# Layer 0 attention: keys transposed three pairs ahead, a pair's values in one group, projections inside the last pair, weights split after the norm

## The edit

Keys are transposed three pairs ahead of their use, at the end of a pair, where they were transposed two pairs ahead in its second half. The three groups of value matmuls of a pair stand together with one semaphore. The first eviction of the odd head goes from ScalarE to VectorE. The inversions are in three pieces. In the last pair, projections of earlier pairs are put between the transposes. GpSimd splits the weights after the second norm, where two of the splits ran beside it. Left out below are the list of semaphore names and the matching edits of waits.

```diff
--- before.py
+++ after.py
@@ -398,16 +398,20 @@
             return ps[:, 2 * n:2 * n + 2, :].rearrange("p a n -> p (a n)")
 
 
-        uses = [("q", 0), ("k", 0), ("q", 1), ("k", 1)]
+        uses = [("q", 0), ("k", 0), ("q", 1), ("k", 1), ("k", 2)]
         for g in range(PAIRS):
             uses += [("a", 2 * g), ("b", 2 * g)]
             if g + 2 < PAIRS:
                 uses.append(("q", g + 2))
-            uses += [("c", 2 * g), ("a", 2 * g + 1), ("b", 2 * g + 1)]
-            if g + 2 < PAIRS:
-                uses.append(("k", g + 2))
-            uses.append(("c", 2 * g + 1))
-        taken = {"q": "q_out", "k": "k_out", "a": "pt_a", "b": "pt_b", "c": "pt_c"}
+            uses += [("c", 2 * g), ("a", 2 * g + 1), ("b", 2 * g + 1), ("c", 2 * g + 1)]
+            if g + 3 < PAIRS:
+                uses.append(("k", g + 3))
+
+        def taken(kind, index):
+
+            if kind == "a":
+                return s[("pt_even", "pt_odd")[index % 2]], index // 2 + 1
+            return s[{"q": "q_out", "k": "k_out", "b": "pt_b", "c": "pt_c"}[kind]], index + 1
 
         def ring(kind, index):
...
@@ -466,7 +470,7 @@
                 def normalize(g):
 
                     for i in range(NT):
-                        pool.wait_ge(s["rs_ready"], 2 * g + (2 if i == NT - 1 else 1))
+                        pool.wait_ge(s["rs_ready"], 3 * g + max(i, 1))
                         for e in range(2):
                             last = pool.tensor_scalar(prob[:, g % 2, e, i, 0:keys(i)], prob[:, g % 2, e, i, 0:keys(i)],
...
@@ -486,8 +490,10 @@
                 step(pool.affine_select(out=k.ident[:], in_=k.ident[:], compare_op=ALU.is_equal, fill=0.0, base=0,
                                         pattern=[[1, P]], channel_multiplier=-1))
                 layernorm_pool(k, pool)
+                layernorm_pool(k, pool, NT, 1)
+
+                pool.wait_ge(k.z_ready, k.n_ln + 2)
                 low(0)
-                layernorm_pool(k, pool, NT, 1)
                 low(1)
                 low(2)
                 pool.memset(nvz[:], 0.0).then_inc(s["nv_zero"], 1)
@@ -503,11 +509,12 @@
                 unit_keys(2)
                 normalize(0)
                 gather_nulls(0)
+                unit_keys(3)
                 for g in range(PAIRS - 1):
                     if g + 2 < PAIRS:
                         pair_bias(g + 2)
-                    if g + 3 < PAIRS:
-                        unit_keys(g + 3)
+                    if g + 4 < PAIRS:
+                        unit_keys(g + 4)
 
                     pool.wait_ge(s["ptr_c"], 2 * g)
                     normalize(g + 1)
...
@@ -597,24 +604,23 @@
                     prepare_k(g)
                 for i in range(NT):
                     exp(0, i)
+                prepare_k(2)
                 for g in range(PAIRS):
-                    more, later = g + 1 < PAIRS, g + 2 < PAIRS
+                    more = g + 1 < PAIRS
                     if more:
                         exp(g + 1, 0)
                     evacuate(2 * g)
                     if more:
                         exp(g + 1, 1)
-                    if later:
+                    if g + 2 < PAIRS:
                         prepare_q(g + 2)
                     if more:
                         exp(g + 1, 2)
-                    evacuate(2 * g + 1)
+                        exp(g + 1, 3)
                     if g:
                         output(g - 1)
-                    if more:
-                        exp(g + 1, 3)
-                    if later:
-                        prepare_k(g + 2)
+                    if g + 3 < PAIRS:
+                        prepare_k(g + 3)
                 act.wait_ge(s["pn_done"], 1)
                 act.activation(pn[:], ps[0:H0 * NULLS, 1, :], ACT.Copy).then_inc(s["pn_out"], 1)
...
@@ -699,8 +705,9 @@
                     v.wait_ge(s["ptr_" + "abc"[n]], h + 1)
                     if h >= 4:
 
-                        v.wait_ge(s["pv_" + "abc"[n]], h // 2 - 1)
-                    v.tensor_copy(pt[h % 4][:, START[n]:START[n + 1]], ps[:, ring("abc"[n], h), 0:WIDTH[n]]).then_inc(s["pt_" + "abc"[n]], 1)
+                        v.wait_ge(s["pv"], h // 2 - 1)
+                    v.tensor_copy(pt[h % 4][:, START[n]:START[n + 1]],
+                                  ps[:, ring("abc"[n], h), 0:WIDTH[n]]).then_inc(s[("pt_odd", "pt_b", "pt_c")[n]], 1)
 
                 v.wait_ge(s["nw_done"], 1)
                 v.tensor_copy(nw[:], ps[0:H0 * NULLS, OB, 0:D]).then_inc(s["nw_out"], 1)
@@ -708,25 +715,29 @@
                     score(0, i)
                     if i == NT - 2:
                         unit_queries(2)
-                invert(0, 0, NT - 1)
-                invert(0, NT - 1, NT)
+                invert(0, 0, 2)
+                invert(0, 2, 3)
+                invert(0, 3, 4)
                 for g in range(PAIRS):
                     more = g + 1 < PAIRS
                     if more:
                         score(g + 1, 0)
                         score(g + 1, 1)
+                        score(g + 1, 2)
                     evacuate(2 * g, 1)
                     if more:
-                        score(g + 1, 2)
+                        invert(g + 1, 0, 2)
                     evacuate(2 * g, 2)
                     if more:
-                        invert(g + 1, 0, NT - 1)
                         score(g + 1, 3)
-                    evacuate(2 * g + 1, 1)
+                    evacuate(2 * g + 1, 0)
+                    if more:
+                        invert(g + 1, 2, 3)
                     if g + 3 < PAIRS:
                         unit_queries(g + 3)
+                    evacuate(2 * g + 1, 1)
                     if more:
-                        invert(g + 1, NT - 1, NT)
+                        invert(g + 1, 3, 4)
                     evacuate(2 * g + 1, 2)
                 v.wait_ge(s["y_tok"], 1)
                 v.tensor_tensor(k.x[:], k.x[:], k.bank(YB).rearrange("p (t d) -> p t d", d=D), ALU.add)
...
@@ -825,22 +835,26 @@
                             at += P
                     last.then_inc(s["ptr_" + "abc"[n]], 1)
 
-                def values(g, n):
-
-                    pe.wait_ge(s["pt_" + "abc"[n]], 2 * g + 2)
-                    if n == 0 and g:
+                def values(g):
+
+                    pe.wait_ge(s["pt_even"], g + 1)
+                    pe.wait_ge(s["pt_odd"], g + 1)
+                    if g:
 
                         pe.wait_ge(s["o_out"], g)
-                    if n == 0 and g == 0:
+                    else:
                         pe.wait_ge(s["nw_out"], 1)
-                    at = START[n]
-                    for kt in GROUPS[n]:
-                        width = S - kt * P
-                        for e in range(2):
-                            last = pe.matmul(ps[e * HD0:(e + 1) * HD0, OB, kt * P:S], vv[:, kt, (2 * g + e) * HD0:(2 * g + e + 1) * HD0],
-                                             pt[2 * (g % 2) + e][:, at:at + width], start=(kt == 0), stop=(kt == NT - 1), skip_group_check=True)
-                        at += width
-                    last.then_inc(s["pv_" + "abc"[n]], 1)
+                    for n, group in enumerate(GROUPS):
+                        if n:
+                            pe.wait_ge(s["pt_" + "abc"[n]], 2 * g + 2)
+                        at = START[n]
+                        for kt in group:
+                            width = S - kt * P
+                            for e in range(2):
+                                last = pe.matmul(ps[e * HD0:(e + 1) * HD0, OB, kt * P:S], vv[:, kt, (2 * g + e) * HD0:(2 * g + e + 1) * HD0],
+                                                 pt[2 * (g % 2) + e][:, at:at + width], start=(kt == 0), stop=(kt == NT - 1), skip_group_check=True)
+                            at += width
+                    last.then_inc(s["pv"], 1)
 
                 def project(g):
                     pe.wait_ge(s["o_out"], g + 1)
@@ -854,40 +868,43 @@
                     prepare_k(g)
                 for n in range(3):
                     score(0, n)
-                for g in range(PAIRS):
-                    more, later = g + 1 < PAIRS, g + 2 < PAIRS
-                    if more:
-                        score(g + 1, 0)
+                prepare_k(2)
+                for g in range(PAIRS - 1):
+                    score(g + 1, 0)
                     transpose_probs(2 * g, 0)
-                    if g:
-                        values(g - 1, 0)
-                    if more:
-                        score(g + 1, 1)
+                    score(g + 1, 1)
                     transpose_probs(2 * g, 1)
-                    if later:
+                    if g + 2 < PAIRS:
                         prepare_q(g + 2)
                     transpose_probs(2 * g, 2)
-                    if g:
-                        values(g - 1, 1)
-                    if more:
-                        score(g + 1, 2)
+                    score(g + 1, 2)
```

(47 more changed lines are left out.)

## The program it belongs to

```python
x = x + _L0_attn_ref(_layernorm(x, axis=-1), gamma, w_q, w_kv, null_kv, q_scale, k_scale, w_out)
...
xn = (x - mu) * rsqrt(var + 1e-5) * gamma        # a second norm of the normed x
q = (xn @ w_q).reshape(b, n, 16, 64).transpose(0, 2, 1, 3)
k, v = split(xn @ w_kv, 2)                        # same reshape
k = concat([nk, k]); v = concat([nv, v])          # two null keys and values per head
q = l2norm(q) * q_scale; k = l2norm(k) * k_scale
sim = einsum('bhid,bhjd->bhij', q, k) * 8 + dist * slope[head]
sim = where(column > row + 2, -big, sim)
out = einsum('bhij,bhjd->bhid', softmax(sim), v)
return out.reshape(b, n, 16 * 64) @ w_out
```

## Where the time went without the edit

| what | value |
|---|---|
| median of 3 executions | 462.03 us (460.4 to 474.71) |
| the profiled execution's own time | 460.23 us |
| its span, slowest of 8 cores | 458.3 us (cores 455.6 to 458.3) |
| busy: TensorE, VectorE, ScalarE, GpSimd | 361.5, 288.8, 276.2, 256.3 us |
| attention 0's last instruction (VectorE adds to x) | begins at 150.01 us |
| one steady pair, 99.72 to 110.42 us | 10.70 us, TensorE busy 9.22 us |

### Profiler output for the unedited kernel

One profiled execution on the slowest core, in us unless ns is written; L12 is line 12 of the kernel. 1 busy time (PEld: TensorE's weight loads), 2 busy tenths in 40 slices (PEclk: granted clock), 3 DMA queues, 4 the chain that ended last, 5 costly groups with the idle time before them and its releaser, 6 DMA issues. The chain is left out here.

```text
span 458.3 us, 6634 instructions; the slowest of 8 cores (455.6 to 458.3 us)
## 1 busy us (share of the span) xinstructions
PE 361.5 (79%) x2061; PEld 247.8 (54%) x2061; DVE 288.8 (63%) x703; ACT 276.2 (60%) x594; POOL 256.3 (56%) x313
## 2 busy tenths in 40 slices
PE   0397588888879475899999999999728676476896
PEld 0285354455448354676676767665415454345785
DVE  5669555555540386658965556569677876363795
ACT  3286765776641144589878787876326787254562
POOL 4986366675330424247987878768642445483063
PEclk9999879999989699599999999999957999889699
DMA  7520000000000002152233322110071000000000
GB/s 167 111 43 2 1 0 1 1 1 2 0 1 0 1 1 57 36 158 72 79 86 92 92 67 72 46 48 23 0 228 49 1 1 0 1 1 1 2 0 11
DMA packets 28578, 17.85 MB, mean 39 GB/s; under 512 B 3640, under 2 KB 27648, under 8 KB 28544
## 3 DMA queue, kind: packets, MB, share of 16 engines
q1 hardware_dynamic: 28544, 17.44, 14.1%
HBM read 17.30 MB, written 0.13 MB: 38 GB/s over the span
## 5 line engine op out<-in xcount | busy, mean ns | idle before, releaser
L1450 DVE TENSOR_TENSOR f_hl<-f_hid,f_hh 128x512 fp32r<-128x512 f32 x40 | 36.7, 917 | 36.4 <-ACT f_hh L1405 35.1
L1433 ACT ACTIVATE f_act_h<-ps 128x512 f32<-128x512 f32 x80 | 47.1, 598 | 19.2 <-PE ps L250 18.9
L471 POOL TENSOR_SCALAR a_prob<-a_prob,a_rsum 128x130 f32<-128x130 f32 (+3 forms) x64 | 35.9, 582 | 36.1 <-DVE a_rsum L696 36.1
L1306 POOL TENSOR_TENSOR f_hl<-f_hid,f_hh 128x512 fp32r<-128x512 f32 x40 | 53.3, 1337 | 3.6 <-ACT f_hh L1405 3.6
L1405 ACT ACTIVATE f_hh<-f_hid 128x512 fp32r<-128x512 f32 x80 | 50.1, 629 | 7.7 <-DVE f_hid L1446 7.6
L1446 DVE TENSOR_TENSOR f_hid<-f_act_h,ps 128x512 f32<-128x512 f32 x80 | 51.2, 681 | 2.4 <-PE ps L1338 2.4
L581 ACT ACTIVATE a_prob<-a_sc,a_nmax 128x130 f32<-128x130 f32 (+3 forms) x64 | 35.3, 554 | 11.1 <-DVE a_nmax L689 10.8
L1298 POOL TENSOR_TENSOR f_gl<-f_raw_g,f_gh 128x512 fp32r<-128x512 f32 x20 | 27.6, 1381 | 24.4 <-ACT f_gh L1391 24.4
L248 PE MATMUL ps<-f_hh,f_dh 128*128 128x512 f32 x80 | 36.1, 451 | 1.4 <-POOL f_dl L1302 1.0
L1582 POOL TENSOR_SCALAR a_prob<-a_prob,a_rsum 128x256 f32<-128x256 f32 (+1 forms) x32 | 18.4, 587 | 30.2 <-DVE a_rsum L1629 30.2
L814 PE MATMUL ps<-a_kT,a_qT 64*128 64x130 f32 (+4 forms) x160 | 25.7, 432 | 11.5 <-issue 7.4
(11 more groups left out here) (322 smaller groups left out, 943.2 us busy)
## 6 DMA issues: line engine op xcount, KB each, us to landing
f_raw_g<-in_expert_gates SPq DMA_DIRECT2D x20, 256.0 KB, 3.5
f_raw_d<-in_expert_downs SPq DMA_DIRECT2D x20, 256.0 KB, 2.9
f_dense<-in_dense_pairs SPq DMA_DIRECT2D x4, 768.0 KB, 9.9
a_qn<-in_L_attn_w_q SPq DMA_DIRECT2D x1, 512.0 KB, 5.5
a_kn<-in_L_attn_w_kv SPq DMA_DIRECT2D x1, 512.0 KB, 7.8
a_vv<-in_L_attn_w_kv SPq DMA_DIRECT2D x1, 512.0 KB, 8.6
a_wo<-in_L_attn_w_out SPq DMA_DIRECT2D x1, 512.0 KB, 4.6
x_resid<-in_x SPq DMA_DIRECT2D x1, 256.0 KB, 3.6
```

Of the source, the lines that this page charges most:

```text
L471: last = pool.tensor_scalar(prob[:, g % 2, e, i, 0:keys(i)], prob[:, g % 2, e, i, 0:keys(i)], rsum[:, g % 2, e, i:i + 1], 0.0, ALU.mult, A ...
L1306: pool.tensor_tensor(hl[w % R][:], hid[w % R][:], hh[w % R][:].bitcast(F32), ALU.subtract).then_inc(s["hl_odd"], 1)
L1433: act.activation(act_h[w % RA][:], k.bank(HB[w % len(HB)]), ACT.Silu).then_inc(s["act_done"], 1)
L1450: v.tensor_tensor(hl[w % R][:], hid[w % R][:], hh[w % R][:].bitcast(F32), ALU.subtract).then_inc(s["hl_even"], 1)
```

## Timing with the edit

Faster: a run takes 2.6% less time than it did.

The changed kernel takes 448.93 us (median of 4 executions, 447.69 to 450.46). Its ratio to the kernel before is 0.9735, 95% interval 0.9675 to 0.9796: faster by 2.0 to 3.3%. Some executions of the kernel before and of the experiments, three of four of experiment 2 among them, ran with one die at a lower clock; ratios leave them out, medians do not. The profiled execution took 447.69 us.

What follows compares the result with a forecast made beforehand. TensorE was taken to set the order in steady pairs, with one hole of 1.48 us. Savings of 7 us (six pairs), about 0.7 (last wait), 4.5 (start) and 0 to 1 (projections) sum to about 13: 448.5 us, range 443.5 to 455.

Steps and rivals of the forecast that it cites:

- The key wait: Steady pairs: TensorE waits 1.48 us before the first scores for ScalarE's key copy; transposing keys a pair earlier removes it.
- next in line: Steady pairs: GpSimd's normalization, 1.38 us for the first head, would now hold the transposes; last scores some 1.8 us earlier.
- 0.3 us of new waiting per pair, 1.2 us saved in each of six pairs, 7 us: Steady pairs: of the 1.48 us hole, 0.3 us returns as other waiting; 1.2 us saved per pair, 7 us in six.
- the last wait: Last pair: its wait of 2.29 us shrinks by about 0.7 us.
- 4.5 us from splitting the weights behind the second norm: Start: the norm's four subtractions fall from 5.54 to about 1.4 us, its GpSimd step comes sooner; 4.5 us, nearly all on path.
- the slack that the forecast gave these constants: Start: GpSimd finishes its constants some 3 us later, but was said to have that slack.
- 0 to 1 us for the last pair: Last pair: projections placed within it are the same TensorE work in another order; 0 to 1 us saved.
- The sum: Whole kernel: savings in steady pairs, last pair's wait, start and projections add to about 13 us; 448.5 us predicted.
- strongest way to no gain: Steady pairs: grouped values delay the odd head's eviction, period stays 10.70 us, kernel about 457 us; no separate chance given.

Runs made afterwards that it cites:

- experiment 2: The changed kernel with keys transposed two pairs ahead again, all else as changed; no ratio, fastest execution 449.94 us.

## Looking back

### Why the prediction came out right, though several of its steps were off

**The main cause.** The kernel got 13 us faster mainly because a pair of heads takes 8.85 us of the pipeline instead of 10.70. Two limits stood right behind each other at the start of a pair: ScalarE's copy of the transposed keys ahead of the scores (TensorE idle 1.48 us), and then the chain that begins with the next pair's last scores and goes through exponential, inversion and GpSimd's normalization to the transposes. Taking away the first alone (keys three pairs ahead in the old kernel) turned it into a wait of 1.00 us for the second: 10.22 us per pair, kernel 0.9954 of before. Taking away the second alone (new order, keys two pairs ahead) left a hole of 0.82 us: 9.75 us per pair. Both together close both: 0.48 and 0.95 us alone, 1.85 together. The lever on the second is the issue time of the last scores, 3.66 us into the pair instead of 5.46, made possible by moving the value matmuls behind them: with only these spread out again, TensorE waited 0.79 us for the normalization, a pair took 10.11 us and the kernel 0.9937 of before. The moved eviction and the divided inversions were never undone alone; with the values spread they were worth 0.11 us of a pair.

**The key wait.** The prediction named ScalarE's copy of the keys, with TensorE idle for 1.48 us, as the hole in a pair. Right. It also named the normalization as next in line and the earlier scores as what would soften it. Right.

**0.3 us of new waiting per pair, 1.2 us saved in each of six pairs, 7 us.** Too small. No waiting was left, and TensorE's own work in a pair, which the forecast took as unchanged, shrank from 9.22 to 8.85 us, 0.30 of it since the value matmuls follow one another (2.30 us where the three groups took 2.60). The saving is 1.85 us in each steady pair, and 11.8 us from the first pair's transposes to the last pair's, where the forecast had about 7.7 with the last wait; that wait itself fell from 2.29 to 1.19 us, 1.1 and not 0.7. Of the 11.8 us, 0.8 is clock: four of eight cores of the kernel before ran the second pair at 0.86 and took 12.29 us for it.

**4.5 us from splitting the weights behind the second norm.** This step failed. The norm's four subtractions did fall from 5.54 to 1.11 us. But the splitting, moved, met two small VectorE operations that stand ahead of the input's low part: they took up to 1.73 and 2.32 us, where they take 0.16 and 0.21 us without it (measured with the splitting put behind them). The Trainium skill, page "Advanced Engine Details and Errata", section "VectorE Performance Modes", says that VectorE's second SBUF port is shared with GpSimd, so that GpSimd's instructions and VectorE's two-port ones block each other. The trace agrees on the subtractions (5.54 us beside the splitting, 1.11 without), and shows the same for an operation with two SBUF inputs of 64 columns (2.32 against 0.21 us). So the first projection began 2.8 us earlier, not 4.5. The rest went between the projections and the first transposes of probabilities: there the granted clock is 0.57 to 0.84 from 44 to 52 us, where it was 0.93 to 1.00 before, and on the slowest core two unit scalings of VectorE beside GpSimd's later constants took 1.57 and 1.53 us, where the kernel before had one of 1.54 and one of 0.68, so the slack that the forecast gave these constants was not quite there. The first transposes come at 56.18 us in the mean over the cores, 55.93 before. With the split alone put back the kernel took 0.9752 of before, with it 0.9735: no difference outside the intervals. That the clock is what takes most of it is borne out, not isolated: from the end of the projections to the first transposes the kernel before took 14.75 us and the changed one 17.67; with the splitting still later, the six cores whose clock stayed at 0.93 or more took 15.3 to 15.8 us, the two at 0.57 took 17.5. By that comparison some 1.9 of the 2.9 us are the clock. The prediction's sum held nothing for the clock in this stretch.

**0 to 1 us for the last pair.** From its first transposes to the addition to x it fell from 18.24 to 16.11 us. The projections' new place is worth 0.2 us (measured by putting them back), the grouped values some 0.3; about 1.6 us are the clock, which was 0.77 in the first 7.3 us and is now 1.00. The kernel with only the value matmuls spread shows this price by itself: four of its cores took 16.1 us here at 1.00, four took 17.7 at 0.77. The higher clock came with the shorter wait ahead, but the wait's length alone does not decide it: with the keys alone ahead the wait was 2.3 us on all cores, and two of eight kept full clock behind it (16.7 us) while six did not (18.1).

**The sum.** 13 us were forecast and 13.0 us of mean span measured, but as 12 from the pairs, 2 from the last pair, nothing from the start, less 0.8 behind attention 0. A pair term that was too small and a start term that was not there cancelled, and some 2.4 us, for which the forecast had nothing, came from the clock in the second and the last pair. That the middle of the range was hit is luck; that most of the gain lies in the pairs is not.

**The other side.** The forecast's strongest way to no gain was that grouped values would push the odd head's eviction, and so the inversion behind it, too late. That eviction was not the limit: with the values grouped TensorE waits for nothing within a steady pair, and with them spread it waits 0.79 us.

### What to carry to other kernels

When a wait of an engine that is otherwise always busy is taken away, look for the chain that arrives just behind it: its slack, here about half a microsecond, is all that the change alone gives. In a pipeline over stages, issue first what starts the longest chain of other engines (here the last scores) and leave what nobody waits for (here the value matmuls) for behind it. Work moved off a contended stretch meets what stands in the next one: list the small operations there, and what is queued behind them.

### What the runs showed of the hardware

- A VectorE operation with two small SBUF inputs that is issued while GpSimd works on SBUF tensors can take until GpSimd's instruction ends: 2.32 us for 64 columns on every core of the changed kernel, 0.21 us with GpSimd idle. The one behind it, 512 columns with one input in PSUM and one in SBUF, took 0.73 us beside the same work.
- Time won in one stage can be lost to TensorE's clock in the next. Behind attention 0, in the cross-attention, TensorE ran at the lower level on some cores of the changed kernel. Windows view, the changed kernel, then the kernel before in the same work:

```profile
158.00:164.60 6.60, 6.60 (x52) 5.41 (x48) 2.70 (x13) 2.69 (x4) 0.91 (x1) 0.56 0.00 0
```

```profile
172.00:176.70 4.70, 4.28 (x62) 3.61 (x66) 3.71 (x21) 3.18 (x6) 1.99 (x2) 1.00 0.00 0
```

  Here 0.56 against 1.00. Between the second and third addition to x in this stage six of the eight cores took 2.0 to 3.3 us in the changed kernel; all took 1.26 before. Core 3 of the kernel with the keys two pairs ahead had 1.26 too, against 3.29 on core 3 of the changed kernel; that is why 4.6 us in attention 0 were only 2.7 us of its span. The Trainium skill, page "TensorE: Matmul & The Clock Gate", section "What's actually happening", describes a gate with two levels, 1.2 and 2.4 GHz, set by how busy TensorE has been of late; the rows fit it, 1.00 as the upper level and 0.56 as nearly all time at the lower. Which cores fall, and when, differed between runs and cores here, and no run controls it.
